# Last stage of a two-layer recurrent/attention/expert kernel: where its tables, weights and rows are fetched, how often its queries are computed, and in which order its engines take their steps

### Which function is being tuned?

```python
q = gelu(xn @ Wq.T + bq) + 0.21              # 4 batches x 2048 tokens, 256 wide
qr = rope(q)                                 # pairs: x1*cos - x2*sin, x2*cos + x1*sin
z = 1.0 / (q . mean(k) + 1e-6)               # per head, 16 heads of 16
out = (qr @ kv) * z                          # kv: 16x16 per head and batch, known by now
res = out + xn
s = (res - mean) / sqrt(var + 1e-12) * gamma + beta
return x1 + s * silu(moe)                    # moe = two partial sums, even and odd experts
```

### What does the change do?

The rope tables that the routing stage loads stay in on-chip memory until the end, and the last stage turns them from there. The weights, the constants, and the first two chunks' rows (turned and unturned) with the first two batches' kv are fetched into lasting buffers during the expert stage; only the expert sums are fetched at the start of the last stage. The queries are computed once; both products of the rotation read the same queries, and the exchange of neighbours is done on the rows of kv instead, by one product with a signed permutation matrix per batch (`kvx`). The kv of batch b+2 is asked for in the last chunk of batch b, not in the chunk after it. On VectorE the `+ 1e-12` of chunk c (`variances`) moves from behind the moments of c to the middle of the normaliser of c+1. On GpSimd the join of chunk c waits until the residual rows of chunk c-1 are added on VectorE, and the final residual of a chunk comes after the join of the chunk two later. Row buffers are threefold, not fourfold.

```diff
+        cs = const("rope", [P, CPB, CT, 2, D])          # filled by route, which had its own before
@@ experts, on the sync engine, in the loop over the 64 experts
+                if e == 2 * U:
+                    last_stage_weights()                # w_q, bias, blocks, gamma, beta
+                if e in (3 * U, 4 * U):
+                    last_stage_chunk(e // U - 3)        # xT, kv, xn, x1 of chunk 0 and 1
@@ final
-    NB, HH = 4, HA // DH
+    NB, HH = 3, HA // DH
-            load_cs(0)
...
-            load_rows(2)
+            load_sums(0)
+            load_sums(1)
+            load_rows(2)
             for c in range(NC):
-                if c + 2 < CPB:
-                    load_cs(c + 2)
+                if c % CPB == CPB - 1 and c // CPB + 2 < B:
+                    load_kv(c // CPB + 2)
                 if c + 3 < NC:
                     load_rows(c + 3)                    # waits for the end of chunk c (before: c - 1)
-                if c % CPB == 0 and 0 < c < NC - CPB:
-                    load_kv(c // CPB + 1)
                 sp.wait_ge(s_fin, c + 1)
@@ tensor: queries(c)
-                for q in range(4):
+                for f in range(DH):
...
-                        ins = pe.matmul(p_q[q][:], w_q[q // 2][:, h, f * P:(f + 1) * P], xT[c % 2][:, h, :],
+                        ins = pe.matmul(p_q[bank(c, f)][:], w_q[:, h, f * P:(f + 1) * P], xT[c % 2][:, h, :],
@@ tensor: key_means(b)
+                pe.matmul(p_x[:, D:2 * D], swap[:], kv[b % 2][:, 0:D], start=True, stop=True).then_inc(s_kmt, 1)
@@ tensor: attend(c)
-                                            kv[b % 2][:, f * P:(f + 1) * P], start=(a == 0), stop=(a == 1))
+                                            (kv, kvx)[a][b % 2][:, f * P:(f + 1) * P], start=(a == 0), stop=(a == 1))
@@ vector: normaliser(c)
                 dve.reciprocal(rz[:], zz[:]).then_inc(s_rz, 1)
+                if c > 0:
+                    variances(c - 1)
@@ gpsimd
             def join(c):
+                if c > 1:
+                    pool.wait_ge(s_re, c)
...
             for c in range(NC):
-                if c > 0:
-                    residual(c - 1)
                 power(c)
                 if c + 2 < NC:
                     join(c + 2)
-            residual(NC - 1)
+                residual(c)
```

More of the change, by code:

```diff
@@ L104, in program @@
             layers(nc, ctx, A, rows, ident, identb, mhalf, qk_d)
+        cs = const("rope", [P, CPB, CT, 2, D])
         with nc.cleanup_on_exit(), ExitStack() as ctx:
[L106 to L110, removed]
+            route(nc, ctx, A, rows, x_in, ssm_out, x1_d, xe_d, xt_d, y_d, odd_d, kv_d, take, put, ident, mhalf, zrow, cs)
+        with nc.cleanup_on_exit(), ExitStack() as both:
+            first = FirstTiles(nc, both)
+            with nc.cleanup_on_exit(), ExitStack() as ctx:
+                experts(nc, ctx, A, x1_d, xe_d, xt_d, y_d, odd_d, kv_d, take, put, ident, first)
+            with nc.cleanup_on_exit(), ExitStack() as ctx:
+                final(nc, ctx, A, x1_d, xe_d, xt_d, y_d, odd_d, kv_d, out_rows, ident, mhalf, first, cs)
 def allocators(nc, ctx, tag=""):
@@ L1668, in _, with route @@
                     sp.wait_ge(stage.s_out[k], 16 * (n // 2))
-def route(nc, ctx, A, rows, x_in, ssm_out, x1_d, xe_d, xt_d, y_d, odd_d, kv_d, take, put, ident, mhalf, zrow):
+def route(nc, ctx, A, rows, x_in, ssm_out, x1_d, xe_d, xt_d, y_d, odd_d, kv_d, take, put, ident, mhalf, zrow, cs):
     sb, ps, sem = allocators(nc, ctx)
@@ L1685, in route @@
     k2, k1 = sb("k2", [P, 2, D]), sb("k1", [P, D])
-    cs = sb("rcs", [P, CPB, CT, 2, D])
     kvm = sb("kvm", [P, P])
@@ L2236, with __init__, experts @@
 RLOADS = 12
-def experts(nc, ctx, A, xe_d, y_d, odd_d, take, put, ident):
+class FirstTiles:
+    def __init__(self, nc, ctx):
+        sb, ps, sem = allocators(nc, ctx)
+        self.xT = [sb(f"fxT{k}", [P, DH, CH]) for k in range(2)]
+        self.kv = [sb(f"fkv{k}", [P, 2 * D]) for k in range(2)]
+        self.xn, self.x1 = ([sb(f"{n}{k}", [P, CT, D]) for k in range(2)] for n in ("fxn", "fx1"))
+        self.w_q, self.brow, self.blk = sb("w_q", [P, DH, D]), sb("fbrow", [P, D]), sb("fblk", [P, P])
+        self.gam, self.bet = sb("gam", [P, D]), sb("bet", [P, D])
+        self.s_w, self.s_blk, self.s_gb = sem("f_weights"), sem("f_blk"), sem("f_gamma_beta")
+        self.s_xT, self.s_kv, self.s_xn, self.s_x1 = (
+            [sem(f"f_{n}{k}") for k in range(2)] for n in ("xT", "kv", "xn", "x1"))
+def experts(nc, ctx, A, x1_d, xe_d, xt_d, y_d, odd_d, kv_d, take, put, ident, first):
     sb, ps, sem = allocators(nc, ctx)
@@ L2255, in _, with last_stage_chunk, last_stage_weights @@
         def _(sp):
+            def last_stage_chunk(f):
+                rowsf = slice(f * CH, (f + 1) * CH)
+                sp.dma_start(first.xT[f][:].rearrange("p f t -> p (f t)"),
+                             xt_d[f * P:(f + 1) * P, :]).then_inc(first.s_xT[f], 16)
+                sp.dma_start(first.kv[f][:], kv_d[f * P:(f + 1) * P, :]).then_inc(first.s_kv[f], 16)
+                sp.dma_start(first.xn[f][:], tiles(xe_d[rowsf, 0:D])).then_inc(first.s_xn[f], 16)
+                sp.dma_start(first.x1[f][:], tiles(x1_d[rowsf, :])).then_inc(first.s_x1[f], 16)
+            def last_stage_weights():
+                sp.dma_start(first.w_q[:], A["L1_attn_Wq"].rearrange("(c p) n -> p c n", p=P)).then_inc(first.s_w, 16)
+                sp.dma_start(first.brow[:], A["L1_attn_bq"].unsqueeze(0).to_broadcast([P, D])).then_inc(first.s_w, 16)
+                sp.dma_start(first.blk[:], A["c_blocks"]).then_inc(first.s_blk, 16)
+                for dst, nm in ((first.gam, "L1_attn_gamma"), (first.bet, "L1_attn_beta")):
+                    sp.dma_start(dst[:], A[nm].unsqueeze(0).to_broadcast([P, D])).then_inc(first.s_gb, 16)
             w1f, w3f, w2f = A["L1_ffn_w1"], A["L1_ffn_w3"], A["L1_ffn_w2"]
@@ L2357, in _, with final @@
                 pool.wait_ge(s_add[e % U], 16 * (NE // U))
-def final(nc, ctx, A, x1_d, xe_d, xt_d, y_d, odd_d, kv_d, out_rows, ident, mhalf):
+def final(nc, ctx, A, x1_d, xe_d, xt_d, y_d, odd_d, kv_d, out_rows, ident, mhalf, first, cs):
     sb, ps, sem = allocators(nc, ctx)
-    NB, HH = 4, HA // DH
-    xn, x1, ym, yo = ([sb(f"{n}{k}", [P, CT, D]) for k in range(NB)] for n in ("fxn", "fx1", "fym", "fyo"))
-    xT = [sb(f"fxT{k}", [P, DH, CH]) for k in range(2)]
-    cs = [sb(f"fcs{k}", [P, CT, 2, D]) for k in range(2)]
+    NB, HH = 3, HA // DH
+    xn, x1 = (t + [sb(f"{n}{k}", [P, CT, D]) for k in range(2, NB)] for t, n in ((first.xn, "fxn"), (first.x1, "fx1")))
+    ym, yo = ([sb(f"{n}{k}", [P, CT, D]) for k in range(NB)] for n in ("fym", "fyo"))
+    xT, kv, w_q, brow, blk, gam, bet = first.xT, first.kv, first.w_q, first.brow, first.blk, first.gam, first.bet
     tab = sb("ftab", [P, CPB, 2, DH, CH])
-    kv = [sb(f"fkv{k}", [P, 2 * D]) for k in range(2)]
     km = [sb(f"fkm{k}", [P, DH, HH]) for k in range(2)]
     ksum, cst = sb("fksum", [P, HA]), [sb(f"fcst{k}", [P, HA]) for k in range(2)]
[L2370 to L2375, removed]
+    kvx, swap = [sb(f"fkvx{k}", [P, D]) for k in range(2)], sb("fswap", [P, P])
+    b_q = sb("b_q", [P, DH])
+    qT = [sb(f"fqT{k}", [P, DH, CH]) for k in range(2)]
     rot = [[sb(f"frot{k}{a}", [P, DH, CH]) for a in range(2)] for k in range(2)]
@@ L2382, in final @@
     p_o, p_z, p_x = ps("fp_o", CT * D), ps("fp_z", 512), ps("fp_x", 512)
-    s_w, s_blk, s_kv = sem("f_weights"), sem("f_blk"), [sem(f"f_kv{k}") for k in range(2)]
-    s_xn, s_x1, s_ym, s_yo = ([sem(f"f_{n}{k}") for k in range(NB)] for n in ("xn", "x1", "ym", "yo"))
-    s_xT, s_cs, s_out = ([sem(f"f_{n}{k}") for k in range(2)] for n in ("xT", "cs", "out"))
+    s_w, s_blk, s_gb, s_kv, s_xT = first.s_w, first.s_blk, first.s_gb, first.s_kv, first.s_xT
+    s_xn, s_x1 = (t + [sem(f"f_{n}{k}") for k in range(2, NB)] for t, n in ((first.s_xn, "xn"), (first.s_x1, "x1")))
+    s_ym, s_yo = ([sem(f"f_{n}{k}") for k in range(NB)] for n in ("ym", "yo"))
+    s_out = [sem(f"f_out{k}") for k in range(2)]
     s_swap, s_bias, s_bq, s_kmt, s_km, s_ksum, s_cst = (
@@ L2391, in final, with tables_at, queries_at, bank @@
         sem("f_" + n) for n in ("rot", "zz", "rz", "os", "re", "st", "mv", "va", "rs", "ga", "be", "gate", "fin"))
-    def fills(c):
-        return 4 * (min(c, CPB - 1) + 1 + c)
+    def tables_at(u):
+        return 6 * u
+    def queries_at(c):
+        return 6 * c + 4 if c < CPB else 6 * CPB + 2 * (c - CPB)
+    def bank(c, f):
+        return 2 * (c % 2) + f
     with nc.Block() as block:
@@ L2398, in _, with load_sums @@
         def _(sp):
[L2399 to L2406, removed]
+            def load_sums(f):
+                k = f % NB
                 if f >= NB:
@@ L2410, in load_rows @@
                 sp.dma_start(yo[k][:], tiles(odd_d[f * CH + 1:(f + 1) * CH + 1, :])).then_inc(s_yo[k], 16)
+            def load_rows(f):
+                k, rowsf = f % NB, slice(f * CH, (f + 1) * CH)
+                load_sums(f)
```

(61 more changed lines are left out.)

### Where does the old version spend its time?

The page is one execution under the profiler, slowest core; times in us unless marked ns, Lnnn a source line. Parts: engine busy times, 40 slices in busy tenths (PEclk is TensorE's granted clock), DMA queues, the critical chain, the costliest instruction groups (busy, mean ns, idle before and its releaser), DMA issues. The chain is left out here.

```text
span 5780.3 us, 79909 instructions
## 1 busy us (share of the span) xinstructions
PE 5119.2 (89%) x26190; PEld 3043.2 (53%) x26190; DVE 4290.9 (74%) x8751; ACT 2982.9 (52%) x6297; POOL 2987.4 (52%) x1603
## 2 busy tenths in 40 slices
PE   7778778777875799999999999999999989998877
PEld 2222223223222477777555666666665555666755
DVE  3999999999999688888333577777753338993258
ACT  4776776776775477776111355555531114442143
POOL 4999899989989455555111344444421110004724
PEclk9898998999987799999999999999999999999988
DMA  5666556565555222222112111111111125445565
GB/s 133 144 152 146 136 145 151 140 144 148 147 125 121 74 89 88 82 88 89 53 55 70 34 34 34 34 34 34 55 33 55 55 70 185 154 142 138 138 210 181
DMA packets 503584, 598.01 MB, mean 103 GB/s; under 512 B 59766, under 2 KB 381060, under 8 KB 499076
## 3 DMA queue, kind: packets, MB, share of 16 engines
q1 hardware_dynamic: 488580, 582.51, 36.8%
q10 hardware_dynamic: 2304, 8.39, 0.5%
q0 software_dynamic: 12288, 2.00, 0.3%
HBM read 429.25 MB, written 180.37 MB: 105 GB/s over the span
## 5 line engine op out<-in xcount | busy, mean ns | idle before, releaser
L651 POOL TENSOR_TENSOR db<-durep,brep 128x2048 f32<-128x2048 f32 x256 | 1162.1, 4540 | 188.7 <-DVE p_h L558 178.1
L510 ACT ACTIVATE p_h<-dlrep,am 128x512 f32<-128x512 f32 x1024 | 704.4, 691 | 196.3 <-DVE hh L569 171.3
L558 DVE TENSOR_TENSOR_SCAN p_h<-p_h,hlast,db 128x512 f32<-128x512 f32 x576 | 717.6, 1276 | 0.0
L1245 POOL TENSOR_TENSOR rn<-n,mhalf 128x16 f32<-128x16 f32 x128 | 375.2, 2931 | 642.8 <-DVE n L1184 642.6
L346 PE MATMUL p_acc<-hh,fold 128*32 128x512 f32 x2048 | 315.9, 693 | 343.2 <-DVE hh L569 341.9
L569 DVE TENSOR_TENSOR hh<-p_h,crep 128x512 f32<-128x512 f32 x768 | 515.2, 671 | 0.0
L1607 POOL TENSOR_TENSOR grstd<-grstd,mhalf 128x4 f32<-128x4 f32 x32 | 32.7, 1021 | 747.1 <-DVE grstd L1528 747.0
L1249 POOL TENSOR_TENSOR rot_cos<-rot_cos,rot_sin 128x1024 f32<-128x1024 f32 x128 | 302.2, 2361 | 220.4 <-DVE rot_sin L1174 220.4
L963 PE MATMUL p_o<-probT,v 128*64 128x128 f32 x4096 | 406.1, 279 | 5.9 <-DVE probT L1157 3.4
L1054 ACT ACTIVATE probT<-p_t 128x512 f32<-128x512 f32 x256 | 152.8, 597 | 482.1 <-PE p_t L950 482.1
L963 PEld LDWEIGHTS p_o<-probT,v 128*64 128x64 f32 x4096 | 344.2, 137 | 90.5 <-issue 70.7
(11 more groups left out here) (281 smaller groups left out, 11974.3 us busy)
## 6 DMA issues: line engine op xcount, KB each, us to landing
dlrep<-delta_rows SPq DMA_DIRECT2D x256, 256.0 KB
durep<-drive_rows SPq DMA_DIRECT2D x256, 256.0 KB
ew<-in_L_ffn_w SPq DMA_DIRECT2D x192, 176.0 KB
first_queries_keys<-qs SPq DMA_DIRECT2D x128, 256.0 KB, 2.1
qk<-first_queries_keys SPq DMA_DIRECT2D x64, 512.0 KB, 3.9
brep<-bc_rows SPq DMA_DIRECT2D x64, 256.0 KB
crep<-bc_rows SPq DMA_DIRECT2D x64, 256.0 KB
delta_rows<-dl SPq DMA_DIRECT2D x64, 256.0 KB
```

What stands on the lines that cost most here:

```text
L510: act.activation(p_h[:, (i % BANKS) * CH:(i % BANKS + 1) * CH], dlrep[use % 2][:, j], ACT.Exp, scale=am[:, q, j, g:g + 1]).then_inc(s_ex, 1)
L558: dve.tensor_tensor_scan(out=state, data0=bank, data1=db[s % 2][:, j], initial=0.0 if first else hlast[:, i % TILES:i % TILES + 1], op0=AL ...
L651: pool.tensor_tensor(out=db[s % 2][:], in0=durep[use % 2][:], in1=brep[c % 2][:, g:g + 1, :].to_broadcast([P, 4, CH]), op=ALU.mult).then_i ...
L1245: pool.tensor_tensor(out=rn[f % 2][:], in0=n2[f % 2][:], in1=mhalf[:], op=ALU.pow).then_inc(s_rn, 1)
```

### How fast was the old version?

| what | us |
|---|---|
| median of 3 runs (lowest, highest) | 5776.52 (5774.85, 5778.72) |
| the profiled execution's own time, and its span | 5782.02, 5780.3 |
| the last stage: first issue, and the end of the span | 5496.27, 5780.3 |
| from the first issue to the first chunk's VectorE L2606 | 36.1 |
| from the start of one chunk's L2606 to the next one's, first to last | 19.6, 33.7, 12.8, 12.8, 12.8, 17.1, 12.8, 12.8, 12.8, 18.2, 12.8, 13.1, 12.8, 12.8, 10.5 |
| from the last chunk's L2606 to the end | 20.8 |
| TensorE for one undisturbed chunk: queries L2463, L2484, L2494 | 7.03, 1.85, 3.82 |
| the same L2484 and L2494 in the chunk at 5687.66 | 3.21, 6.61 |
| ScalarE for one chunk's gate: table load, Silu L2542 | 1.28, 1.06 |
| ScalarE for a chunk's four Gelus L2535: table load, each | 1.28, 0.69 |
| VectorE in an undisturbed chunk: end of L2612 to end of L2626 | 6.28 |
| TensorE for the turning of one chunk's table L2454 | 3.67 |

### What was expected?

VectorE was taken to bound steady chunks at 12.77 us, TensorE just behind at 12.7, and transfers the start. Savings of 11, 23, 10 and 4 us made 48 less: 5729 us, range 5716 to 5748.

### Did it help?

The kernel needs nearly the same time, 0.27% less.

The changed kernel takes 5760.48 us (median of 13 runs, 5755.52 to 5762.16) against 5775.53 us before (13 runs, 5770.97 to 5779.36): a ratio of 0.9973, 95% interval 0.9964 to 0.9981, or 15 us less. The forecast was 5729 us, in a range of 5716 to 5748. The direction was right, and two thirds of the gain are missing.

The account below looks back on a forecast made before the run.

Parts of the forecast that it names:

- first issue of the stage to the first chunk's product: Last stage's start: fetching only expert sums and halving query products and Gelus gives 25 us instead of 36.1, 11 less.
- from there to the third chunk's: Chunk 0 to chunk 2 of the last stage: 30 us estimated instead of 53.4, 23 less.
- kv asked for sooner: what two chunks take above the others: Two later chunks, 17.1 and 18.2 us, wait for kv; asked for a chunk sooner it comes in time, 10 less.
- twelve steady chunks: Last stage's steady chunks: moved small addition saves up to 0.6 us each, against a new cycle and later row requests; 4 less.
- the added transfers: Expert stage: the experts may lose a few us to the transfers fetched during it.
- The chain: Steady chunks: join 2.49, Silu 1.06, table load 1.28, two Gelus 1.3 make 6.2 us plus hand-over, against VectorE's 6.28.
- The 0.6 us of that addition: Steady chunks: VectorE's small addition, 0.76 us, should take 0.17 once moved, up to 0.6 less in each of 12.
- The way to the other side, TensorE's lower clock: Last stage: TensorE at the lower clock throughout would make 17 us a chunk, about 5783 us; chance of slower 0.02.

### Why was the prediction right in direction and wrong in size?

The main cause of the missing gain: in the changed kernel GpSimd's join of the two expert sums runs while VectorE has its products with gamma, both read two operands from on-chip memory, and VectorE stands until the join has ended. Those products take 3.76 us instead of 1.67 in each steady chunk, and the chunk 14.78 us instead of 12.77. Twelve chunks make 24 us. With a write of the same buffers in the join's place they take 1.67, the chunk 12.70, and the kernel 5731.3 us; with the order and the four sum buffers of before, and all the rest of the change kept, the chunk takes 12.77 and the kernel 5730.2 us, 44 less than before. Two parts of the change put the join there, and each is enough by itself: the order of before with three sum buffers takes 5752.6 us (14.86 a chunk, the same products stand), and the new order with four buffers and without the added wait 5751.2 us (14.57 a chunk; there it is the addition of the rows that stands, 3.10 us for 1.23). That the time with the old order and four buffers comes so close to the 5729 that was forecast is in part luck: in that run the start gained about 8 us more than forecast, the kv about 5 less, and the steady chunks nothing where 4 were counted.

Term by term, from the two traces:

| step | forecast, us | measured, us |
|---|---|---|
| first issue of the stage to the first chunk's product | -11 | -14.4 (36.1 to 21.7) |
| from there to the third chunk's | -23 | -22.6 (53.4 to 30.7) |
| kv asked for sooner: what two chunks take above the others | -10 | -7.7 (9.8 to 2.1) |
| twelve steady chunks | -4 | +24.1 (12 x 2.01) |
| last chunk and tail | 0 | +1.6 |
| sum within the stage | -48 | -19.0 |

The stage also began 2.0 us earlier, which makes 21 us between the two spans, and 15 us between the medians. In the traces of the four experiments, whose stages ahead are those of the change, it began 3.9 to 6.4 us earlier than before: the experts lost nothing to the added transfers that these traces show, and the few us are spread between executions.

- **The start was right in kind, and 3 us too small.** The tables wait for no transfer any more, and the third chunk is reached 37 us sooner. That its gate waits for the delayed join was foreseen: it follows the second after 20.2 us, and after 15.0 with the old order.
- **kv was right in kind.** The wait is gone. About 1 us stays in each of the two chunks concerned: VectorE's work for the new batch (the key means, their constants and kv's second form), which stands between rotation and normaliser and took 1.02 us from 5604.90 on, 0.4 of it for the second form. The forecast took the whole excess as won.
- **The step that failed is the one on the steady chunks: "I count 4 less in all".** It had seen that the delayed join starts a chain of join 2.49, Silu, table load and Gelu of about 6.2 us beside VectorE's 6.28, and that rows are asked for later. The chain does not bind: the Gelus end at 5570.34 and the rotation starts at 5572.36, after VectorE's own work (without the 2.1 us the two would have been about level, an estimate from the same rows). What was left out is that VectorE's 6.28 us would not stay 6.28 with the join inside them: they became 8.37. The profile of before had a sign of it: VectorE's small addition (`+ 1e-12`) took 0.76 us and ended with GpSimd's residual, and took 0.17 in the first chunk, without it. It was read as a trait of that one instruction and place, not as a sign that other VectorE instructions may stand for GpSimd too. (The addition reads one operand only, and no run took it by itself.)
- **The 0.6 us of that addition were not gained either.** It takes 0.10 in its new place, but the residual now meets the rotation, which takes 3.06 instead of 2.35. Net, the chunk gains 0.07.
- **The way to the other side, TensorE's lower clock, did not bind.** The granted clock did fall: a mean of 0.82 of 2.4 GHz in the steady part, where it was 1.00 before (windows of after and of before: start:end, us, busy us of PE, PEld, DVE, ACT, POOL, PEclk, DMA share, GB/s).

```profile
5607.00:5727.00 120.00, 89.27 (x445) 73.28 (x445) 116.57 (x198) 39.14 (x40) 47.37 (x25) 0.82 0.63 202
```

```profile
5586.00:5632.00 46.00, 43.20 (x209) 27.79 (x208) 44.51 (x86) 23.56 (x27) 20.97 (x10) 1.00 0.72 221
```

TensorE waits for VectorE in every steady chunk now, and with the old order and four buffers the mean clock was 0.82 as well, from 5540 to 5700, while the chunk took 12.77. VectorE is busy 97% of the first window; the bound has not moved, its work has become longer.

The Trainium skill's rule on the shared interface ("SBUF — State Buffer", "Who interferes with whom") agrees with the traces: two operands on both sides, 3.76 us for 1.67; a GpSimd that only writes, 1.67; a VectorE product with one operand from the accumulator's memory beside the join, 1.23 as ever. The same section says that the one that comes second is blocked until the first has finished; here one single instruction of up to 2579 ns among others of 478, ending 0.28 us after the join, shows it.

### What carries over to other kernels?

Before a GpSimd instruction is moved, look in the trace at what VectorE does in its new place: beside instructions that read two operands from on-chip memory most of its duration was added to VectorE's path here (2.1 of 2.5 us beside the products with gamma, 1.9 of 2.3 beside the addition of the rows), beside ones that read one of them from the accumulator it cost nothing. A buffer taken away, or a load asked for a chunk later, moves the instructions that wait for the load, and what that cost here showed up nowhere as idle time of VectorE. An instruction whose time differs from place to place (0.76 and 0.17 us) is a sign to look at what runs beside it.

### What did the runs show of the hardware?

VectorE's busy time contains the time it stands for GpSimd: it shows no gap, only a longer instruction. It goes the other way too: GpSimd's power -1/2 takes 1.02 us beside VectorE's product of attention and normaliser, and 1.92 us when it starts just after VectorE's rotation has, as before the change and in the run with the old order and four sum buffers:

```profile
5603.29 1.92 POOL L2707 TENSOR_TENSOR frs<-frs,mhalf 128x4 f32<-128x4 f32 x1
```

Two operands are not the only case. In the same run VectorE's scaling of the key sums for a new batch, which reads one tensor, took 1.39 us instead of the 0.17 that it takes in the change, and ended 0.03 us after the join that ran beside it. This is why those two chunks took 15.0 us there and not about 13.8. The reciprocal (0.55) and the moments (1.40), which read one tensor too, took as long beside GpSimd as alone; what tells them apart no run here shows.

```profile
5591.32 1.39 DVE L2621 TENSOR_SCALAR fcst<-fksum 128x16 f32<-128x16 f32 x1
```

TensorE's clock in the chunk of the change that was shown: TensorE had stood 2.1 us for VectorE, and its next products still ran at 2.4 GHz (the sixteen of L2516 took 1.92 us). The clock fell while it worked: from 5564.1 to 5566.4 the granted clock was 0.50 (1.2 GHz) and a pair of products took 0.63 us, from 5567.2 to 5568.0 it was 1.00 again and a pair took 0.39. Timeline of after, then windows (start:end, us, busy us of PE, PEld, DVE, ACT, POOL, PEclk, DMA share, GB/s):

```profile
5560.91 1.92 PE L2516 MATMUL fp_z<-fkm,fqT 128*128 128x8 f32 x16 [2.10 <-DVE zz L2626]
...
5564.15 0.64 PE L2526 MATMUL fp_o<-fkv,frot 128*128 128x128 f32 x2
...
5567.20 0.39 PE L2526 MATMUL fp_o<-fkv,frot 128*128 128x128 f32 x2
```

```profile
5564.10:5566.40 2.30, 2.30 (x13) 2.30 (x12) 2.30 (x2) 0.00 (x0) 2.26 (x1) 0.50 1.06 342
5567.20:5568.00 0.80, 0.80 (x10) 0.80 (x9) 0.76 (x3) 0.78 (x2) 0.00 (x0) 1.00 0.79 213
```
